# One more chunk per pass by seven block products, a sum made by an accumulating transfer, and a first pair handled tile by tile

## The diff under test

- Nine chunks per pass in place of eight are computed by seven products, and the list of pairs is another one, with two adjacent pairs four times in place of twice.
- The signs of the sums are chosen so that S1 is A21 + A22. Once the raw chunk is in SBUF, GpSimd issues a transfer that adds A22, read again from HBM, to the raw block A21 in place. S1 is then split with the raw blocks, in the first group of the chunk (four blocks), and the second group holds three. VectorE makes S2 with one subtraction, then S3 and S4 with one more of double width.
- In the passes after the first, GpSimd's queue also holds the output additions and the fills, now issued at fixed chunks.
- The first pair of tiles is loaded, centred, transposed, rectified and projected one tile at a time; the first xg chunk is loaded in four blocks, over two queues, and the loads are ordered anew. There are 8 and 1 warm-up matmuls in place of 10 and 2, and `res` moves in SBUF.

```diff
@@ -13,22 +13,26 @@
 CHUNKS = PASSES * STEPS
 XRING = 3
 EPS = 1e-5
-WARMUP = 10
-WARM_GAP = 2
+WARMUP = 8
+WARM_GAP = 1
 A22, A11, A12, A21 = range(4)
 G11, G21, G12, G22 = range(4)
-S1, S3, S2, S4 = range(4)
+S1 = A21
+S2, S3, S4 = range(3)
 T1, T3, T2, T4 = range(4)
 BA, BE, BF, BG, C11, C12, C21, C22 = range(8)
-FAST = (1, 3, 5, 7, 8, 10, 12, 13)
+FAST = (1, 2, 4, 6, 7, 9, 10, 12, 13)
+
+
+ADD_AT, FILL_AT = 3, 7
 def pass_of(c):
...
@@ -191,11 +205,11 @@
                 src = xg[pass_of(c)] if pair_of(c) == PAIRS else adj[pass_of(c), pair_of(c)]
                 sp.dma_start(raw_of(c)[:, :], src).then_inc(raw_loaded[place(c)], 16)
-            load_x(0)
+            sp.dma_start(X[:, 0, 0], xn[0, :, 0]).then_inc(x00_loaded, 16)
             sp.dma_start(w3raw, w3).then_inc(w3_loaded, 16)
-            load_x(1)
+            sp.dma_start(raw[:, 0, 1], xg[0, :, 1]).then_inc(xg_loaded[0], 16)
+            sp.dma_start(raw[:, 0, 3], xg[0, :, 3]).then_inc(xg_loaded[1], 16)
             load_w2(0)
-            sp.dma_start(raw[:, 0, 2:4], xg[0, :, 2:4]).then_inc(raw_loaded[0], 16)
             load_chunk(1)
             load_x(2)
             load_w2(1)
@@ -261,9 +275,9 @@
                 if n >= 3:
                     pool.wait_ge(t4L_ready, n - 2)
                 nc.gpsimd.tensor_tensor(Tf[:, T1], b12, b11, ALU.subtract).then_inc(tpart, 1)
-                nc.gpsimd.tensor_tensor(Tf[:, T3], b22, b12, ALU.add).then_inc(tpart, 1)
+                nc.gpsimd.tensor_tensor(Tf[:, T3], b22, b12, ALU.subtract).then_inc(tpart, 1)
                 pool.wait_ge(tpart, 3 * n + 1)
-                nc.gpsimd.tensor_tensor(Tf[:, T2], b22, Tf[:, T1], ALU.add).then_inc(tpart, 1)
+                nc.gpsimd.tensor_tensor(Tf[:, T2], b22, Tf[:, T1], ALU.subtract).then_inc(tpart, 1)
                 pool.wait_ge(tpart, 3 * n + 3)
                 nc.gpsimd.tensor_tensor(T4f[:, n % 3], b21, Tf[:, T2], ALU.subtract).then_inc(tf_ready, 1)
@@ -279,22 +293,32 @@
                 if s == PAIRS // 2:
                     pool.dma_start(out[0], xt[0]).then_inc(out_filled, 16)
-            for p in range(PASSES - 1):
-                pool.wait_ge(out_filled, 16 * (p + 1))
-                pool.wait_ge(complete, 4 * (p + 1))
-                pool.dma_start(out[p], res[:], accum_op=ALU.add).then_inc(out_stored, 16)
-                pool.wait_ge(out_stored, 16 * (p + 1))
-                if p + 1 < PASSES - 1:
-                    pool.dma_start(out[p + 1], xt[p + 1]).then_inc(out_filled, 16)
-                else:
-                    pool.dma_start(res[:], xt[p + 1]).then_inc(res_loaded, 16)
+            for c in range(STEPS, CHUNKS):
+                p = pass_of(c)
+                if fast(c):
+                    raw_in(pool, c)
+                    pool.dma_start(raw_of(c)[:, S1], adj[p, pair_of(c), :, A22], accum_op=ALU.add)\
+                        .then_inc(s1_loaded[place(c)], 16)
+                if c % STEPS == ADD_AT:
+                    pool.wait_ge(out_filled, 16 * p)
+                    pool.wait_ge(complete, 4 * p)
+                    pool.dma_start(out[p - 1], res[:], accum_op=ALU.add).then_inc(out_stored, 16)
+                if c % STEPS == FILL_AT:
+                    pool.wait_ge(out_stored, 16 * p)
+                    if p < PASSES - 1:
+                        pool.dma_start(out[p], xt[p]).then_inc(out_filled, 16)
+                    else:
+                        pool.dma_start(res[:], xt[p]).then_inc(res_loaded, 16)
         @block.scalar
         def _(act):
+            act.dma_start(X[:, 0, 1], xn[0, :, 1]).then_inc(x_loaded[0], 16)
             act.dma_start(w1raw, w1).then_inc(w1_loaded, 16)
-            act.dma_start(raw[:, 0, 0:2], xg[0, :, 0:2]).then_inc(xg_half_loaded, 16)
+            act.dma_start(raw[:, 0, 0], xg[0, :, 0]).then_inc(xg_loaded[0], 16)
             act.wait_ge(eps_ready, 1)
             nc.scalar.activation(warm[:], eps[:], ACT.Sqrt, bias=eps[:]).then_inc(warmed, 1)
+            act.dma_start(X[:, 1], xn[1]).then_inc(x_loaded[1], 16)
+            act.dma_start(raw[:, 0, 2], xg[0, :, 2]).then_inc(xg_loaded[1], 16)
             def slot_free(g):
                 if before(g) is not None:
@@ -302,21 +326,19 @@
             def a_high(c):
                 g = first_group(c)
-                blocks = 3 if fast(c) else 4
                 raw_in(act, c)
+                if fast(c):
+                    s1_in(act, c)
                 slot_free(g)
-                nc.scalar.activation(high_of(g)[:, 0:blocks], raw_of(c)[:, 0:blocks], ACT.Copy).then_inc(aH_ready, 2)
+                nc.scalar.activation(high_of(g)[:, :], raw_of(c)[:, :], ACT.Copy).then_inc(aH_ready, 2)
                 if fast(c):
                     act.wait_ge(s_ready, sum(fast(d) for d in range(c)) + 1)
                     slot_free(g + 1)
-                    nc.scalar.activation(high_of(g + 1)[:, :], S[:], ACT.Copy).then_inc(aH_ready, 2)
+                    nc.scalar.activation(high_of(g + 1)[:, 0:3], S[:, 0:3], ACT.Copy).then_inc(aH_ready, 2)
             def xg_high(half):
                 b = slice(2 * half, 2 * half + 2)
-                if half == 0:
-                    act.wait_ge(xg_half_loaded, 16)
-                else:
-                    act.wait_ge(raw_loaded[0], 16)
+                act.wait_ge(xg_loaded[half], 32)
                 nc.scalar.activation(aH[:, 0, b], raw[:, 0, b], ACT.Copy).then_inc(aH_ready, 1)
             def h_high(s):
@@ -325,6 +347,12 @@
                     act.wait_ge(vP_ready, s - 1)
                 nc.scalar.activation(hH[:, s % 2], hT[s % 2], ACT.Relu).then_inc(hH_ready, 1)
+            def h_high_first():
+                act.wait_ge(hT00_ready, 1)
+                nc.scalar.activation(hH[:, 0, :, 0:P], hT[0][:, :, 0:P], ACT.Relu).then_inc(hH00_ready, 1)
+                act.wait_ge(hT_ready, 1)
+                nc.scalar.activation(hH[:, 0, :, P:2 * P], hT[1][:, :, P:2 * P], ACT.Relu).then_inc(hH_ready, 1)
+
             def v_high(s):
                 act.wait_ge(vf_ready, s + 1)
                 nc.scalar.activation(V[:, :, s, 0, :], vf[:, s % 2], ACT.Copy).then_inc(vH_ready, 1)
@@ -355,6 +383,10 @@
             def finish_first():
                 act.wait_ge(bias_loaded, 16)
+
+                act.wait_ge(vL_ready, PAIRS)
+                act.wait_ge(tL_ready, len(FAST))
+                act.wait_ge(t4L_ready, len(FAST))
                 for j in range(4):
                     act.wait_ge(summed, 4 * first_group(STEPS - 1) + j + 1)
                     nc.scalar.activation(res[:, j], acc[:, j], ACT.Identity, bias=bias_s[:, j % 2:j % 2 + 1])\
@@ -362,10 +394,10 @@
             act.wait_ge(w1_loaded, 16)
             nc.scalar.activation(w1H[:], w1raw, ACT.Copy).then_inc(w1H_ready, 1)
-            deviation(0)
+            h_high_first()
             act.wait_ge(w3_loaded, 16)
             nc.scalar.activation(V[:, :, PAIRS, 0, :], w3raw, ACT.Copy).then_inc(w3H_ready, 1)
-            h_high(0)
+            deviation(0)
             xg_high(0)
             xg_high(1)
             deviation(1)
@@ -405,28 +437,26 @@
                 n = sum(fast(d) for d in range(c))
                 r = raw_of(c)
                 raw_in(dve, c)
+                s1_in(dve, c)
                 if n:
                     dve.wait_ge(aL_ready, 2 * first_group(max(d for d in range(c) if fast(d))) + 4)
                 if pass_of(c) >= 2:
                     dve.wait_ge(complete, 4 * pass_of(c))
-                nc.vector.tensor_tensor(S[:, S1:S3 + 1], r[:, A21:A21 + 1].to_broadcast([P, 2, G]), r[:, A22:A11 + 1],
-                                        ALU.subtract).then_inc(spart, 1)
-                dve.wait_ge(spart, 2 * n + 1)
-                nc.vector.tensor_tensor(S[:, S2], r[:, A11], S[:, S1], ALU.subtract).then_inc(spart, 1)
-                dve.wait_ge(spart, 2 * n + 2)
-                nc.vector.tensor_tensor(S[:, S4], r[:, A12], S[:, S2], ALU.subtract).then_inc(s_ready, 1)
+                nc.vector.tensor_tensor(S[:, S2], r[:, S1], r[:, A11], ALU.subtract).then_inc(s2_ready, 1)
+                dve.wait_ge(s2_ready, n + 1)
+                nc.vector.tensor_tensor(S[:, S3:S4 + 1], r[:, A22:A12 + 1:A12 - A22],
+                                        S[:, S2:S2 + 1].to_broadcast([P, 2, G]), ALU.subtract).then_inc(s_ready, 1)
             def a_low(c):
                 g = first_group(c)
-                blocks = 3 if fast(c) else 4
                 dve.wait_ge(aH_ready, 2 * g + 2)
-                nc.vector.tensor_tensor(low_of(g)[:, 0:blocks], raw_of(c)[:, 0:blocks],
-                                        high_of(g)[:, 0:blocks].bitcast(f32), ALU.subtract).then_inc(aL_ready, 2)
+                nc.vector.tensor_tensor(low_of(g)[:, :], raw_of(c)[:, :], high_of(g)[:, :].bitcast(f32), ALU.subtract)\
+                    .then_inc(aL_ready, 2)
             def s_low(c):
                 g = first_group(c) + 1
                 dve.wait_ge(aH_ready, 2 * g + 2)
```

(80 more changed lines are left out.)

## The computation

```python
def reference(x, adj, L0_gnn_x, L0_gnn_weight, L0_gnn_bias):   # x (4096,256), adj (4096,4096), L0_gnn_x (4096,256)
    h = jnp.maximum(_layernorm(x, axis=-1), 0.0)
    support = jnp.concatenate((adj @ h, adj, L0_gnn_x), axis=1)
    return x + support @ L0_gnn_weight + L0_gnn_bias           # weight (256+4096+256, 256)
```

## The kernel as it stood

| | |
|---|---|
| time, median of 3 runs | 401.47 us (401.31 to 402.89) |
| profiled execution | 401.42 us, its span 399.6 us, granted clock 0.998 |
| TensorE matmuls | 393.8 us busy (99%), 1840 instructions |
| VectorE | 339.0 us busy (85%) |
| ScalarE | 197.9 us busy (50%) |
| GpSimd | 50.8 us busy (13%) |
| HBM read, written | 84.41 MB, 7.34 MB |
| `raw<-adj`, 64 loads of 1024 KB | 5.0 us from issue to landing |
| `out<-res` from GpSimd, 3 of 1024 KB, accumulating | 8.4 us from issue to landing |

### Profiler output for the unedited kernel

One profiled execution on the slowest core, in us unless ns is written; L12 is line 12 of the kernel. 1 busy time (PEld: TensorE's weight loads), 2 busy tenths in 40 slices (PEclk: granted clock), 3 DMA queues, 4 the chain that ended last, 5 costly groups with the idle time before them and its releaser, 6 DMA issues.

```text
span 399.6 us, 4893 instructions
## 1 busy us (share of the span) xinstructions
PE 393.8 (99%) x1840; PEld 326.6 (82%) x1840; DVE 339.0 (85%) x384; ACT 197.9 (50%) x168; POOL 50.8 (13%) x143
## 2 busy tenths in 40 slices
PE   8999999999999999999999999999999999999996
PEld 7888888888888888888888888888888888888884
DVE  3999988888776988889976999889886999889884
ACT  4554543643637655454483355455481455475520
POOL 3185413632500000000000100000000100000000
PEclk9999999999999999999999999999999999999999
DMA  7958564874626997545556697635663996525202
GB/s 256 411 204 311 215 261 159 318 261 165 231 105 235 285 410 284 198 168 206 216 195 226 147 364 278 265 105 212 221 259 151 232 372 239 210 105 215 102 0 105
DMA packets 16134, 88.91 MB, mean 222 GB/s; under 512 B 1856, under 2 KB 1856, under 8 KB 6976
## 3 DMA queue, kind: packets, MB, share of 16 engines
q1 hardware_dynamic: 15120, 80.48, 53.6%
q0 software_dynamic: 704, 7.34, 6.9%
q10 hardware_dynamic: 288, 0.79, 0.7%
HBM read 84.41 MB, written 7.34 MB: 230 GB/s over the span
## 4 chain that ended last, share of the span: by engine, by line
PE 90%; DVE 5%; DMA 3%; issue 1%; ACT 0%; SPq 0%; ACTq 0%; DVEq 0%
PE acc L597 28%; PE acc L598 28%; PE acc L601 28%; DMA raw<-xg 2%; PE acc L706 1%; PE acc L701 1%; PE acc L702 1%; DMA X<-xn 1%; PE acc L687 1%; DVE bn L441 1%; DVE aL L423 1%; DVE hL L465 1%; DVE vf L478 1%; DVE aL L435 1%; DVE xc L456 0%
## 5 line engine op out<-in xcount | busy, mean ns | idle before, releaser
L597 PE MATMUL acc<-aH,V 128*128 128x512 f32 x448 | 176.8, 395 | 0.0
L598 PE MATMUL acc<-aH,V 128*128 128x512 f32 x448 | 175.4, 391 | 0.0
L308 ACT ACTIVATE aH<-raw 128x2048 fp32r<-128x2048 f32 (+1 forms) x67 | 118.1, 1762 | 70.4 <-PE acc L601 70.0
L423 DVE TENSOR_TENSOR aL<-raw,aH 128x2048 fp32r<-128x2048 f32 (+1 forms) x67 | 139.3, 2095 | 9.5 <-ACT aH L308 9.5
L601 PE MATMUL acc<-aL,V 128*128 128x512 f32 x448 | 128.4, 391 | 0.2 <-DVE aL L423 0.2
L601 PEld LDWEIGHTS acc<-aL,V 128*128 128x128 f32 x448 | 84.0, 188 | 18.9 <-DVE aL L423 0.6
L597 PEld LDWEIGHTS acc<-aH,V 128*128 128x128 f32 x448 | 84.2, 188 | 17.6 <-issue 0.2
L598 PEld LDWEIGHTS acc<-aH,V 128*128 128x128 f32 x448 | 84.2, 188 | 17.3
L312 ACT ACTIVATE aH<-S 128x2048 fp32r<-128x2048 f32 x24 | 46.1, 1919 | 48.6 <-PE acc L601 31.0
L429 DVE TENSOR_TENSOR aL<-S,aH 128x2048 fp32r<-128x2048 f32 x24 | 54.9, 2289 | 11.9 <-ACT aH L312 11.9
L412 DVE TENSOR_TENSOR S<-raw 128x1024 f32<-128x1024 f32 x24 | 29.4, 1226 | 4.5 <-DMA raw<-adj 2.2
(11 more groups left out here) (62 smaller groups left out, 264.2 us busy)
## 6 DMA issues: line engine op xcount, KB each, us to landing
raw<-adj SPq DMA_DIRECT2D x64, 1024.0 KB, 5.0
X<-xn SPq DMA_DIRECT2D x16, 256.0 KB, 5.4
w2s<-w SPq DMA_DIRECT2D x16, 256.0 KB, 2.8
raw<-xg SPq DMA_DIRECT2D x3, 1024.0 KB, 6.3
out<-res POOLq DMA_DIRECT2D x3, 1024.0 KB, 8.4
res<-xt POOLq DMA_DIRECT2D x1, 1024.0 KB, 7.6
out<-res SPq DMA_DIRECT2D x4, 256.0 KB, 2.5
raw<-xg ACTq DMA_DIRECT2D x1, 512.0 KB, 6.8
```

Of the source, the lines that this page charges most:

```text
L308: nc.scalar.activation(high_of(g)[:, 0:blocks], raw_of(c)[:, 0:blocks], ACT.Copy).then_inc(aH_ready, 2)
L423: nc.vector.tensor_tensor(low_of(g)[:, 0:blocks], raw_of(c)[:, 0:blocks], high_of(g)[:, 0:blocks].bitcast(f32), ALU.subtract).then_inc(aL_ ...
L597: nc.tensor.matmul(acc[:, bank], weights[0], high_of(g)[:, b], start=first, stop=False)
L598: return nc.tensor.matmul(acc[:, bank], weights[1], high_of(g)[:, b], start=False, stop=False)
```

## Forecast, written ahead of the run

The prediction took TensorE to bound the kernel almost everywhere, so fewer matmuls shorten it if VectorE and the loads keep up. Sum: 401.5 - 2.1 (ninth chunk) - 0.4 (start) = 399.0 us, range 397.8 to 400.8.

## Timing with the edit

New time over old: 1.0298, so slower.

| | before | after |
|---|---|---|
| time, median of 6 runs each | 401.78 us (401.31 to 402.89) | 415.17 us (409.39 to 417.12) |
| profiled execution, its span | 401.42, 399.6 us | 415.3, 413.5 us |
| granted clock, mean | 0.998 | 0.988 |
| TensorE busy | 393.8 us | 396.6 us |
| VectorE, GpSimd busy | 339.0, 50.8 us | 332.6, 80.3 us |

In the same runs the ratio of after to before is 1.0298, 95% interval 1.0265 to 1.0331.

A forecast was written before the change was run, and what follows sets the result against it.

The forecast's parts named there:

- I estimate 3 to 4 us: S1's accumulating 256 KB transfer behind the raw load: 3 to 4 us estimated, with 8.4 us left before the S operations.
- Only behind the 1 MB output addition on the same queue can it come late: S1 transfer on GpSimd's queue: late only if queued behind the 1 MB output addition; no separate cost in the sum.
- TensorE should ride over that: TensorE if S1 comes late behind the output addition: expected to keep running; no loss in the sum.
- The strongest way to the other side: Passes: S1 late, VectorE unable to catch up, TensorE still 2 us a pass, 405 us; slower by over 0.5% given 0.08.
- The ninth chunk: Three passes: one more fast chunk each removes 9 matmuls of 0.229 us, -2.1 us, all on the path.
- The start: First tiles and xg loads: projection starts some 0.7 us sooner, about 0.6 us kept, less VectorE's give-back: -0.4 us.
- fewer bytes lie ahead of xg's first blocks: Loads at the start: fewer bytes before xg's first blocks, so about 0.6 us of the earlier projection is kept.

## Review

### Why the prediction was wrong

**The outcome and its cause.** The kernel became 3% slower, 415.17 against 401.78 us, because ScalarE and VectorE wait for S1, whose accumulating transfer is issued only when the raw load has landed. With S1 made by VectorE instead and all the rest of the change kept, the kernel took 401.05 us: the wait is worth 14.1 us. With the same transfers issued into a block that nothing reads it took 400.45 us, so their use of the DMA engines is not what costs.

**The step that failed: "I estimate 3 to 4 us" for the S1 transfer, to be fitted into 8.4 us of slack.** It took 6.4 us in the median, 4.0 at best and 11.2 at worst, and the raw load ahead of it took 6.0 and not 5.0. The slack was too large as well. The forecast took 13.4 us, from the time at which a slot of the ring comes free to the time at which VectorE turns to the sums, from one steady chunk of the kernel before. With the new list of chunks and S1 made by VectorE that time was only 10.2 to 11.9 us at twelve of 26 fast chunks, while load and S1 together took 12.4 us by their medians and up to 19.7 us in the tail. At the start of pass 1 it was 4.8 us both before and with the new list: even the kernel before had VectorE wait 2.2 us there for a raw load, and after the change VectorE waited 10.0 us.

**"Only behind the 1 MB output addition on the same queue can it come late."** This failed too. With no large output transfer between the first and the last S1 of a pass (and one output addition left out) the kernel still took 406.49 us. The slowest S1 transfer, 11.2 us, was issued when the last large transfer of its queue had landed; beside it ran raw loads of later chunks.

**"TensorE should ride over that."** It did not. TensorE stood still for 2.85, 1.47 and 4.65 us in the windows of passes 1, 2 and 3. In the profiled executions the span is 15.0 us longer than that of the kernel with S1 by VectorE, which runs the same matmuls: 8.7 us of it is TensorE idle (16.9 against 8.2 us), and 6.3 us is the same matmuls taking longer (396.6 against 390.3 us busy). The second part was in no term of the sum. After the 2.77 us pause at 141 us the next five microseconds show a mean granted clock of 0.68 and 17 matmuls where 24 are usual, and over the whole run the clock was 0.988 against 0.998. Some of it is not S1's: between 10 and 20 us, before any S1 transfer, the granted clock was 0.83 in this execution and 1.00 in those of all the other kernels, which is an estimated 1.7 us lost (17% of ten).

**The strongest way to the other side was right in kind**: S1 late behind the output transfers and on adjacent fast chunks, no time for VectorE to catch up, TensorE standing still. It was given 405 us and 2 us a pass, where passes 1 to 3 lost 5.1, 2.1 and 7.0 us against the kernel with S1 by VectorE, and slower by over 0.5% was given a chance of 0.08. How the loss of 14 us is made up: with the large output transfers out of the way the kernel took 406.49 us, and with a plain copy of the same size in the place of the accumulating one (the sum left out) 405.67 us. By these medians each of the two, the accumulating form and the large transfers on the same queue, costs some 9 us while the other is there, and so they overlap.

**The ninth chunk: right.** The forecast was 2.1 us saved on the path by one more chunk of seven products in each of three passes. Passes 1 to 3 took 254.45 us with S1 by VectorE against 256.54 before: 2.1 us.

**The start: wrong sign.** The forecast was 0.4 us gained by handling one tile at a time with xg's blocks ahead. Alone on the kernel before it measured 402.67 against 401.91 us, 0.8 us lost. The projection did begin 0.7 us sooner (6.54 against 7.21 us), but xg's first two blocks were taken up at 8.95 us in place of 7.96. The failed step is "fewer bytes lie ahead of xg's first blocks": by the order of issue they do not. Before, x's first pair and w1 (512 KB) were issued ahead of xg's first half, at 1.17 us, and w3 (256 KB) beside it. After, x's first pair, w1 and w3 (768 KB) were issued ahead of its first two blocks, at 1.65 and 1.66 us, and the block on ScalarE's queue then took 7.27 us where the half had taken 6.78. TensorE then waited 1.95 us for them, in the changed kernel. Which of the reorderings makes them slower in flight was not tried.

**How the transfers share the engines.** Between 130 and 140 us, where raw loads, the S1 transfer and an output addition were under way together, the DMA share was 1.03 and S1 took 7.40 us, against 4.0 for the quickest. The Trainium skill, page "DMA: Bandwidth & Descriptors", section "Issuing engines are not separate DMA queues", says that transfers issued by ScalarE, SyncE and GpSimd all run on the same 16 DMA engines and interleave. The trace agrees. The quickest plain transfer of 256 KB in the place of S1 took 3.3 us and the median one 4.7. By the fit in the section "Anatomy of one DMA — SWDGE (gpsimd) path" of the same page of the Trainium skill (2.0 us and the bytes over 436 GB/s) a transfer of 256 KB alone would take an estimated 2.6 us; no run here shows that.

### What to carry to other kernels

A transfer that may start only when another has landed adds its whole latency, queueing included, to the time from a free buffer to ready operands; hold the sum of both in their slow cases, not one median, against the shortest time that the buffer ring gives under the new order of work, and look at the places where the ring starts up. Replacing 0.7 us of an engine that has 15% to spare by such a transfer is a bad trade: here the addition on VectorE cost nothing measurable. Price a stall of TensorE above its length, as the clock may fall behind it.

### What the runs showed of the hardware

- An accumulating transfer of 256 KB from HBM into SBUF costs clearly more than a plain copy of the same size: its queue's packets numbered 4592 against 2864 with a plain copy in its place, their time was 17.8% against 13.7% of the span, and it landed after 6.4 us against 4.7. Part of a difference in landing can be the execution's: accumulating ones landed after 6.6 us where nothing waited for them (an execution of 400.14 us), and after 5.1 us with the output transfers out of the way (402.70 us).
- A kernel whose engines wait for such transfers spreads widely: 409.4 to 417.1 us over six executions, 402.7 to 408.3 over ten with the output transfers out of the way, against 401.3 to 402.9 for the kernel before and 400.1 to 400.6 with the same transfers and nothing waiting for them. One profiled execution, and more so the fastest, says little of the median there.
- An extra load of the DMA engines can be free: against the kernel with S1 by VectorE their share rose from 0.67 and 0.64 to 0.87 and 0.79 in passes 1 and 2 and raw loads went from 5.5 to 5.9 us, and with nothing waiting for the extra transfers the kernel took 400.45 us against 401.05.
- The length of a pause did not decide alone whether TensorE's granted clock fell from 2.4 to 1.2 GHz behind it. It fell after pauses of 2.77 us (0.68 in the next five microseconds) and 2.69 us (0.66 between 362 and 367 us) in the changed kernel, and not after 2.42 and 2.13 us in two of the others; but at the start it fell after 1.95 us in the changed kernel, and not after 2.37 us with the start alone.
